# Ten weight splits of the first slot on GpSimd instead of ScalarE and VectorE

## What was changed

Of the 16 weight tiles, numbered (1, e) for W1 and (2, e) for W2, ten move to GpSimd: (1, 4) to (1, 7) and (2, 2) to (2, 7). GpSimd makes each in three steps, one after the other: scale into a new f32 buffer, copy to fp16, subtract. It does so after `keys(1, 1)` and before `solve(1, 0)`. It also waits for the weights' scales before `keys(1, 0)`. TensorE waits for these tiles on a new semaphore.

```diff
+        scaled_w = sb("scaled_w", [P, F])
...
-        LATE_W1 = {9: 4, 13: 5, 17: 6, 21: 7}
-        LATE_W2 = {3: 2, 7: 3, 11: 4, 15: 5, 19: 6, 23: 7}
-        LOW_1 = {1: 2, 5: 3, 10: 4, 14: 5, 18: 6, 22: 7}
-        LOW_2 = {0: 0, 3: 1, 4: 2, 8: 3, 12: 4, 16: 5, 20: 6, 24: 7}
+        LOW_1 = {1: 2, 5: 3}
+        LOW_2 = {0: 0, 3: 1}
+        SPLIT = ((2, 2), (1, 4), (2, 3), (1, 5), (2, 4), (1, 6), (2, 5), (1, 7), (2, 6), (2, 7))
...
             pool.wait_ge(ld_ready, 2)
+            pool.wait_ge(scale_ready, 3)
             keys(1, 0)
             keys(1, 1)
+            for k, (layer, e) in enumerate(SPLIT):
+                w, parts = (w1f[:, e, :], w1p[:, :, e, :]) if layer == 1 else (w2words[:, e * FB * D:(e + 1) * FB * D], w2p[:, :, e, :, :].rearrange("p a c d -> p a (c d)"))
+                pool.tensor_scalar(scaled_w[:, :], w, wmax[:, 3 + layer:4 + layer], None, ALU.mult).then_inc(w_scaled, 1)
+                pool.wait_ge(w_scaled, 2 * k + 1)
+                pool.tensor_copy(parts[:, 0, :], scaled_w[:, :]).then_inc(w_scaled, 1)
+                pool.wait_ge(w_scaled, 2 * k + 2)
+                pool.tensor_tensor(parts[:, 1, :], scaled_w[:, :], parts[:, 0, :], ALU.subtract).then_inc(w_split, 1)
+                pool.wait_ge(w_split, k + 1)
             solve(1, 0)
...
-                    if before is None and u in LATE_W1:
-                        high_1(LATE_W1[u])
-                    if before is None and u in LATE_W2:
-                        high_2(LATE_W2[u])
...
                     if before is None and c == 0:
-                        pe.wait_ge(w1_lo, e + 1)
+                        if (1, e) in SPLIT:
+                            pe.wait_ge(w_split, SPLIT.index((1, e)) + 1)
+                        else:
+                            pe.wait_ge(w1_lo, e + 1)
                     up(u)
+                    if before == (0, 0) and u == 0:
+                        pe.wait_ge(w_split, len(SPLIT))
                     if before is None and u >= DOWN_LAG and (u - DOWN_LAG) % TILES == 0:
-                        pe.wait_ge(w2_lo, (u - DOWN_LAG) // TILES + 1)
+                        if (2, (u - DOWN_LAG) // TILES) in SPLIT:
+                            pe.wait_ge(w_split, SPLIT.index((2, (u - DOWN_LAG) // TILES)) + 1)
+                        else:
+                            pe.wait_ge(w2_lo, (u - DOWN_LAG) // TILES + 1)
```

More of the change, by code:

```diff
@@ L215, in preln_layer @@
         w1_hi, w1_lo, w2_hi, w2_lo = sem("w1_hi"), sem("w1_lo"), sem("w2_hi"), sem("w2_lo")
+        w_scaled, w_split = sem("w_scaled"), sem("w_split")
         m = {k: sem("moe_" + k) for k in
```

## What the kernel has to compute

```python
x = L0_attn_out                                  # 8 x 512 x 128
x = x + _L0_attn_ref(_layernorm(x), ...)         # chunks, triangular solve, scan over the chunks
x = x + _L0_ffn_ref(_layernorm(x), Wr, br, W1, b1, W2, b2)

def _L0_ffn_ref(x, Wr, br, W1, b1, W2, b2):      # 8 experts, H = 128, F = 512
    probs = jax.nn.softmax(x @ Wr + br, axis=-1)
    gate = probs * keep                          # top-p 0.8
    h = jax.nn.relu(jnp.einsum('bth,ehf->betf', x, W1) + b1[None, :, None, :])
    y = jnp.einsum('betf,efh->beth', h, W2) + b2[None, :, None, :]
    return jnp.einsum('bte,beth->bth', gate, y)
```

## Baseline

| | before |
|---|---|
| median of 3 runs | 547.75 us (547.16 to 550.16) |
| profiled execution, own time | 547.81 us |
| its span | 546.0 us |
| TensorE matmul busy | 495.0 us (91%) |
| VectorE busy | 438.3 us (80%) |
| ScalarE busy | 421.8 us (77%) |
| GpSimd busy | 203.6 us (37%) |
| one fp16 copy of a W1 tile by ScalarE, median | 736 ns |
| one remainder of a W1 tile by VectorE, median | 797 ns |
| one remainder of a W2 tile by VectorE, median | 750 ns |

### Its profile

One profiled execution on the slowest core, in us unless ns is written; L12 is line 12 of the kernel. 1 busy time (PEld: TensorE's weight loads), 2 busy tenths in 40 slices (PEclk: granted clock), 3 DMA queues, 4 the chain that ended last, 5 costly groups with the idle time before them and its releaser, 6 DMA issues. The chain is left out here.

```text
span 546.0 us, 13573 instructions
## 1 busy us (share of the span) xinstructions
PE 495.0 (91%) x5031; PEld 380.0 (70%) x5031; DVE 438.3 (80%) x1234; ACT 421.8 (77%) x775; POOL 203.6 (37%) x496
## 2 busy tenths in 40 slices
PE   8978969998999799988999799888997999889997
PEld 7967826776777577756876677666875687666675
DVE  5888778988988689786888689777989686878776
ACT  2565679877886789778887789778887888879994
POOL 7008620486088305870088205860188101000000
PEclk9799979999999999999999999999999999999999
DMA  7932100100200010002000100002000000000000
GB/s 207 271 88 79 46 23 4 43 20 7 50 21 20 17 40 20 22 7 49 2 20 20 36 20 20 21 7 50 2 21 1 11 2 20 1 2 2 20 3 20
DMA packets 32734, 18.26 MB, mean 33 GB/s; under 512 B 9884, under 2 KB 30748, under 8 KB 32668
## 3 DMA queue, kind: packets, MB, share of 16 engines
q1 hardware_dynamic: 32224, 17.19, 11.8%
q10 hardware_dynamic: 444, 0.20, 0.1%
HBM read 12.27 MB, written 5.12 MB: 32 GB/s over the span
## 5 line engine op out<-in xcount | busy, mean ns | idle before, releaser
L1558 PEld LDWEIGHTS bank<-w2p,hp 128*128 128x128 f16 x3072 | 190.6, 98 | 87.0 <-issue 19.8
L1189 DVE TENSOR_TENSOR hp<-w1f,hp 128x512 f16<-128x512 f32 x256 | 179.3, 700 | 70.1 <-ACT hp L674 67.9
L1558 PE MATMUL bank<-w2p,hp 128*128 128x128 f16 x3072 | 212.7, 219 | 20.6 <-DVE x_all L1168 20.4
L670 ACT ACTIVATE w1f<-bank,b1s 128x512 f32<-128x512 f32 x256 | 176.5, 690 | 57.0 <-PE bank L1573 44.7
L1573 PE MATMUL bank<-xp,w1p 128*128 128x512 f16 x768 | 209.5, 382 | 4.5 <-ACT hp L674 4.2
L674 ACT ACTIVATE hp<-bank,b1s 128x512 f16<-128x512 f32 x256 | 175.6, 686 | 0.0
L1573 PEld LDWEIGHTS bank<-xp,w1p 128*128 128x128 f16 x768 | 66.9, 98 | 42.4 <-ACT hp L674 6.0
L491 POOL TENSOR_TENSOR Yb<-Yb,Yt 128x120 f32<-128x120 f32 (+14 forms) x210 | 90.0, 429 | 16.5
L1168 DVE SCALAR_TENSOR_TENSOR x_all<-bank,gates,x_all 128x128 f32<-128x128 f32 x256 | 87.6, 343 | 2.4 <-PE bank L1558 0.6
L489 POOL TENSOR_TENSOR Yt<-Zb,Yb 128x120 f32<-128x120 f32 (+14 forms) x210 | 74.9, 357 | 16.5
L463 POOL TENSOR_TENSOR x_all<-Qs,x_all 128x512 f32<-128x512 f32 x6 | 8.5, 1416 | 150.9 <-ACT x_all L540 150.9
(11 more groups left out here) (232 smaller groups left out, 568.6 us busy)
## 6 DMA issues: line engine op xcount, KB each, us to landing
Zb<-lt_blocks SPq DMA_DIRECT2D x7, 512.0 KB, 4.5
x_all<-in_L_attn_out_dram SPq DMA_DIRECT2D x4, 512.0 KB, 5.7
w1f<-in_L_ffn_W_dram SPq DMA_DIRECT2D x1, 2048.0 KB, 10.7
w2f<-in_L_ffn_W_dram SPq DMA_DIRECT2D x8, 256.0 KB, 7.4
rk_rows<-rk SPq DMA_DIRECT2D x8, 256.0 KB, 2.5
out_dram<-x_all SPq DMA_DIRECT2D x7, 256.0 KB, 2.3
wkt<-rk_rows SPq DMA_DIRECT2D x6, 256.0 KB, 2.8
lt_blocks<-LT SPq DMA_DIRECT2D x28, 16.0 KB, 1.5
```

The costliest lines, as they stand in the source:

```text
L670: act.activation(hf[u % 2], bank[UP[u % 2]][:, :], ACT.Relu, bias=b1s[:, e, c:c + 1], scale=H_SCALE).then_inc(m["hf"], 1)
L1189: dve.tensor_tensor(hp[e % 2][:, 1, c, :], hf[u % 2], hp[e % 2][:, 0, c, :], ALU.subtract).then_inc(m["hlo"], 1)
L1558: ins = pe.matmul(dn(n, h, e, i), hp[e % 2][:, a, c, i * P:(i + 1) * P], w2p[:, w, e, c, :], start=(c == 0 and j == 0), stop=(c == FB - 1 ...
```

## On the chip

Slower: a run takes 1.4% more time than it did.

The changed kernel took 556.11 us (median of 4 runs, 554.59 to 557.47), the kernel before 548.15 us beside it (547.16 to 550.16): ratio 1.014, 95% interval 1.0093 to 1.0186. It is about 8 us slower. Its four times fall into two pairs, 554.59 and 554.78, 557.44 and 557.47 us; the profile is of the run of 557.44 us.

A forecast was written before the change was run, and what follows sets the result against it. No single engine was taken to set the first slot's pace; GpSimd's chain had no slack, and VectorE's wait swallowed the 2.9 us local gain. Then +0.9 - 1.3 = -0.4 us gave 547.3 us, range 544.3 to 551.3.

The forecast's parts named there:

- The relief: First slot: ten copies off ScalarE gain 1.5 us, two late subtractions off VectorE 1.4 us; about 2.9 us locally.
- The price of a split: GpSimd's pause: scale, copy, subtract and three steps of about 0.08 us take 2.7 to 3.8 us, taken as 3.1.
- a hold of VectorE: First slot: no term given; VectorE's load only made GpSimd's copy dearer, 0.61 us quiet and 1.08 us busy.
- The late solve: GpSimd's chain to the second slot: ten splits end near 103.7 us, so VectorE's transpose starts 0.9 us later.
- route to slower: Splits at upper price: 38 us, end at 110.7, transpose 7.9 us late, time 553.5 us; chance of slower 0.28.
- work queued ahead: After VectorE's transpose at the second slot's start: already queued work absorbs about 1.3 us of delay.
- its bad case: Splits at their upper price: transpose 7.9 us late, some 2 us absorbed, time 553.5 us; chance of slower 0.28.

## Afterwards

### Why the prediction was wrong

The prediction said about no change, 547.3 us; the change cost 8 us, 556.1 against 548.2 us. The main cause has two parts. GpSimd's work holds VectorE up in the first slot, the first of the eight passes through the experts, and with it ScalarE and TensorE: that slot takes 4.6 us longer. And the ten splits (a split makes one weight tile: scale, copy, subtract) take 4.08 us each and end about 6 us after the input of GpSimd's triangular solve has landed, so that VectorE waits 3.5 us before it can transpose the solve's result at the start of the second slot. Counted from the first unit of work of the first slot to that transpose, the changed kernel takes 75.89 us against 67.68 us, 8.2 us more, and the rest of the kernel takes 0.7 us less (405.27 against 405.96 us).

1. **The relief was sized too large.** The prediction expected 2.9 us from taking ten copies off ScalarE and ten subtractions off VectorE. With the ten splits taken from ScalarE and VectorE and done by nobody, the transpose came 1.7 us sooner and the time was 547.58 against 547.92 us, no difference that the times can show. Between 90 and 100 us TensorE was then busy 9.96 of 10 us: it had no more slack to give. Freeing ScalarE and VectorE only moved the limit by that much.

2. **The price of a split was too low.** The prediction took 3.1 us, with 2.7 to 3.8 us as bounds; measured were 4.08 us. The step at fault is the scaling: it was priced like a copy, 0.61 to 1.08 us, and took 1.56 to 2.01 us. The copy to fp16 (0.61 to 1.10 us) and the subtraction (1.15 to 1.66 us) were about as priced. A row of a copy is no price for a multiplication by a per-partition scalar on GpSimd. The lower bound was also added up wrongly: two copies of 0.61 us, an add of 1.41 us and three steps of 0.08 us are 2.9 us, not 2.7 us. At 3.1 us GpSimd would have been done some 31 us after the first unit, an estimate, and the solve's input landed 35 us after it.

3. **The effect on VectorE was left out altogether.** The prediction used VectorE's load only to make GpSimd's instructions dearer, never the other way round; a hold of VectorE was a term put at nothing. This is the step that weighs most: of the 9.9 us by which the ten splits set the transpose back (from 65.99 us after the first unit, with no splits at all, to 75.89 us), 6.3 us were lost in the slot itself. An instruction of VectorE on 32 elements with two SBUF inputs took 0.19 us before and 1.13 us when it met GpSimd's subtraction, and ended together with it; the subtraction of each unit rose from 685 to 824 ns in the mean. Operations with one input in PSUM and one in SBUF kept their 0.34 us. The Trainium skill states in "SBUF — State Buffer", section "SBUF: two separate sides": the port pair that the two engines share is an exclusive lock, wanted by VectorE for an instruction in a 2-port mode and, when GpSimd reads SBUF, for one with two SBUF inputs. For these two kinds of operands, 1.13 us in place of 0.19 us and an unchanged 0.34 us, the trace agrees. Small instructions with one SBUF input grew as well: a cast of 96 elements from 0.20 to 1.17 us beside GpSimd's subtraction. With only six of the ten splits, so that the solve started on time, the kernel still took 551.37 us; with the subtraction of those six replaced by a one-input instruction, 547.89 us. So the two-input subtraction cost 3.5 us more there than a one-input instruction in its place.

The trace of the kernel before shows the effect already, in the second slot, where GpSimd works beside VectorE. GpSimd's product first, then the same VectorE instruction on 32 elements, 0.92 us long and done with it:

```profile
152.76 1.07 POOL L447 TENSOR_TENSOR ldU<-upto,sc_ld 128x512 f32<-128x512 f32 x1
```

```profile
152.96 0.92 DVE L1128 TENSOR_TENSOR k<-k 128x32 f32<-128x32 f32 x1
```

The prediction took two copies of GpSimd, 0.61 and 1.08 us, as beside a quiet and a busy VectorE. That reading is wrong: beside the copy of 0.61 us, at 71.09, VectorE was busy too, from 71.08 on, but with an operand in PSUM:

```profile
71.08 1.11 DVE L973 SCALAR_TENSOR_TENSOR S<-S,sc_ced,bank 128x128 f32<-128x128 f32 x4
```

4. **The late solve was named, but its size came out near by luck.** The prediction's route to slower had GpSimd done at 110.7 us and the transpose 7.9 us late; the transpose came 8.2 us late when counted from the first unit. But there all of it was lateness of the solve, passed on in full. Here the slot itself was 4.6 us late (the second slot starts 72.25 us after the first against 67.67 us), and 3.6 us were waited on top. Nor was the lateness passed on in full: the solve starts 10.7 us later than before, counted from the first unit (41.13 against 30.46 us), and the transpose only 8.2 us later. From the start of the solve to the transpose it is 34.8 us instead of 37.2 us, 1.3 us less in the solve and 1.2 us less on the way back. That the late solve reaches the main loop was read rightly: with all ten splits but the one-input instruction in place of the subtraction, the slot was back within 1.0 us of the kernel before, VectorE waited 9.74 us for the solve's result, and the kernel took 557.82 us.

5. **Little was absorbed.** The prediction let work queued ahead swallow 1.3 us of a late transpose, 2 us in its bad case; the rest of the kernel gave back 0.7 us. In the kernel with ten splits and the one-input instruction, ScalarE's longest wait for VectorE was 8.8 us where VectorE had waited 9.7 us.

The account, by the start of the transpose counted from the first unit: the relief -1.7 us (67.68 to 65.99); six splits on GpSimd +5.6 us (65.99 to 71.61), of which 3.7 us go when the subtraction has one input (67.90); the last four +4.3 us (71.61 to 75.89), 1.1 us of it in the slot and the rest almost all wait for the solve. Together +8.2 us.

TensorE's clock is no large part of this. The changed kernel was at 0.50, 1.2 GHz, from 5.5 to 15.8 us after the first unit, the kernel with six splits from 4.9 to 11.7 us. They do the same work up to 25.2 us, and the thirteenth unit starts 28.87 and 28.73 us after the first. With six splits the clock was low for 6.8 us of that time, as long as before the change.

What stays open: the shares of scaling and copy in the 1.9 us that remain with the one-input instruction (67.90 against 65.99 us) are read from the lengths of instructions, and no run left one of them out. Nor is it shown why the solve and its way back took 2.5 us less when they started late.

### What to carry to other kernels

An engine that is idle is not free: work given to GpSimd while VectorE works on SBUF, with two inputs there above all, is paid for by VectorE. So price it both ways, and look for the growth in VectorE's smallest instructions, first of all in the kernel that you have: here it stood in the trace before the change, 0.92 us in place of 0.19 us. Before filling a pause, look at what ends it: this one ended with a transfer whose result led with hardly any slack to the next slot, so work that ended 6 us after the input had landed came out as a wait of 3.5 us in the main loop. And relief of ScalarE and VectorE was worth 1.7 us of the 2.9 us expected here, where TensorE had few gaps to close.

### What the hardware showed that was not expected

A 128x512 f32 multiplication by a per-partition scalar takes GpSimd at least 1.56 us, longer than the shortest subtraction of two tensors of that size (1.15 us) and two and a half times its copy (0.61 us). With the factor as a constant and fp16 output it still takes 1.49 us.

GpSimd's two kinds of instructions also hold VectorE for different times. Beside the subtraction of 1.16 us, VectorE's two-input instruction on 32 elements waited until its end (1.13 us in place of 0.19 us). Beside a one-input multiplication of 1.49 us it took 0.58 us and ended 0.84 us before GpSimd did, and a subtraction of VectorE that began 1.15 us after the start of another such multiplication ran undisturbed in 0.69 us. The Trainium skill, "SBUF — State Buffer", section "SBUF: two separate sides", has the lock held for the whole instruction. By that rule both would have waited to GpSimd's end; for the one-input multiplication the measurement differs, and it decides: here VectorE's two-input instructions were held for about the first half microsecond only. That is not so for all of VectorE's instructions: one of 24 elements with one input and a constant, which began 1.15 us into a multiplication of 1.56 us, took 0.44 us in place of 0.17 us and ended together with it (77.69 and 77.66 us).
